# Order of the first loads and of VectorE's work in the patch embedding of an audio tower

**Trace summary.** How to read it: one execution, slowest core, us unless ns; L and a number is a source line. 1 busy time by engine, 2 the same in 40 slices (tenths; PEclk the granted TensorE clock), 3 DMA queues, 4 the chain that set the end, 5 groups by cost and what they waited for, 6 DMA issues and landing times. The chain is left out here.

```text
span 689.1 us, 10250 instructions
## 1 busy us (share of the span) xinstructions
PE 662.2 (96%) x3318; PEld 475.0 (69%) x3334; DVE 503.5 (73%) x964; ACT 231.1 (34%) x394; POOL 219.6 (32%) x226
## 2 busy tenths in 40 slices
PE   7998999999999999989999999999999999989995
PEld 3466777666667776668888896666766666657884
DVE  4869677777767777775555557768777878779986
ACT  1312223223332232334343323222222322335783
POOL 2114444444454444423454420000000000024995
PEclk9999999999999999999999999999999999999998
DMA  8602232223343222013000002434325343000001
GB/s 258 257 0 92 107 108 107 107 107 134 130 161 107 107 107 107 16 57 99 0 0 0 1 1 74 124 97 129 111 71 152 85 128 96 17 0 1 1 1 55
DMA packets 18954, 57.04 MB, mean 83 GB/s; under 512 B 3968, under 2 KB 3968, under 8 KB 18928
## 3 DMA queue, kind: packets, MB, share of 16 engines
q1 hardware_dynamic: 18928, 56.71, 25.1%
HBM read 55.78 MB, written 0.92 MB: 82 GB/s over the span
## 5 line engine op out<-in xcount | busy, mean ns | idle before, releaser
L1159 PE MATMUL bank<-xT,wring 128*128 128x448 f32 (+1 forms) x456 | 152.8, 484 | 0.6 <-ACT xT L484 0.6
L1159 PEld LDWEIGHTS bank<-xT,wring 128*128 128x128 f32 x456 | 80.0, 190 | 67.5 <-issue 66.5
L366 POOL TENSOR_TENSOR rstd<-mv,half 112x1 f32<-112x1 f32 x32 | 17.6, 549 | 261.9 <-DVE mv L665 250.5
L383 POOL TENSOR_TENSOR regB<-regB 128x512 bf16<-128x512 bf16 x48 | 55.6, 1159 | 130.5 <-DVE regB L777 130.5
L1114 PE MATMUL acc<-zT,woring 128*128 128x448 f32 x240 | 95.6, 541 | 0.0
L1114 PEld LDWEIGHTS acc<-zT,woring 128*128 128x128 f32 x240 | 43.3, 190 | 33.4 <-issue 33.4
L1171 PE MATMUL bank<-wring,xT 128*112 128x128 f32 x512 | 60.1, 275 | 1.0 <-issue 0.2
L1171 PEld LDWEIGHTS bank<-wring,xT 128*112 128x112 f32 x512 | 59.4, 180 | 0.7
L384 POOL TENSOR_TENSOR regA<-regB 128x512 bf16 (+1 forms) x48 | 55.8, 1162 | 8.3 <-POOL regB L383 7.3
L755 DVE TENSOR_TENSOR smT<-bank,clip 112x448 f32<-112x448 f32 x32 | 20.0, 625 | 46.3 <-PE bank L1092 46.3
L509 ACT ACTIVATE sm<-sm 112x28 f32<-112x28 f32 x32 | 7.2, 226 | 128.6 <-DVE sm L735 128.6
(11 more groups left out here) (164 smaller groups left out, 1278.9 us busy)
## 6 DMA issues: line engine op xcount, KB each, us to landing
wring<-wqkv SPq DMA_DIRECT2D x16, 768.0 KB, 4.7
regB<-wf SPq DMA_DIRECT2D x16, 768.0 KB, 6.3
regB<-words SPq DMA_DIRECT2D x128, 66.0 KB, 2.2
woring<-wo SPq DMA_DIRECT2D x32, 256.0 KB, 2.7
wring<-wq SPq DMA_DIRECT2D x16, 384.0 KB, 3.2
regA<-w_tok SPq DMA_DIRECT2D x4, 512.0 KB, 8.0
wrope<-wr SPq DMA_DIRECT2D x8, 256.0 KB, 4.0
regA<-x SPq DMA_DIRECT2D x4, 448.0 KB, 8.6
```

Source lines behind the costliest of these rows:

```text
L383: link(nc.gpsimd.tensor_tensor(qr[:, cc], absw[s][:, cc], qd[:, cc], ALU.add))
L1159: last = mm(dst[:, cols_], w[:, at + k * P:at + (k + 1) * P], xT[:, k, cols_], start=(k == 0), stop=(k == KD - 1))
```

**Starting point.**

- time, median of 3 runs: 688.74 us (687.85 to 691.43)
- profiled execution, its time / its span: 690.84 us / 689.1 us
- TensorE matmul busy: 662.2 us (96%)
- VectorE busy: 503.5 us (73%)
- ScalarE / GpSimd busy: 231.1 us (34%) / 219.6 us (32%)
- mean granted TensorE clock: 0.987
- DMA moved: 57.04 MB, mean 83 GB/s

**Task.**

```python
x = x[:, :n_patch * TIN, :].reshape(bsz, n_patch, TIN * F)   # 64 x 7 x 1024
x = layer_norm(x, g1, b1, EPS)
x = jnp.einsum('bpd,dh->bph', x, W) + b                      # W: 1024 x 512
h = layer_norm(x, g2, b2, EPS)
...
h = h + _L0_attn_ref(_layernorm(h, axis=-1), L0_attn_W_K, L0_attn_W_Q, L0_attn_W_V, L0_attn_W_O)
h = h + _L0_ffn_ref(_layernorm(h, axis=-1), L0_ffn_w_gate_up, L0_ffn_w_proj)
h = h + _L1_attn_ref(_layernorm(h, axis=-1), ...)
h = h + _L1_ffn_ref(_layernorm(h, axis=-1), ...)
```

**Patch.** The four weight chunks are issued behind the first patch tile and the columns, ahead of the second patch tile, and no longer behind the second. VectorE does the first tile's `patch_back` ahead of the second tile's statistics, and no longer between these and the second tile's scaling.

```diff
                 sp.dma_start(xt[0:TT, t, :], x[tok(t), :]).then_inc(x_in[t], 16)
                 if t == 0:
                     sp.dma_start(cols_s[:], cols).then_inc(cols_in, 16)
-                if t == 1:
                     for c in range(4):
                         kk = slice(2 * c, 2 * c + 2)
                         sp.dma_start(wtok[:, kk, :], w_tok[:, kk, :]).then_inc(tok_in[c], 16)
...
             patch(0, masks)
             dve.wait_ge(cols_in, 16)
-            patch(1, lambda: patch_back(0))
+            patch_back(0)
+            patch(1, lambda: None)
             patch(2, lambda: patch_back(1))
             patch(3, lambda: None)
```

**Forecast.** TensorE was taken to bound the kernel. The late second tile and VectorE's uncovered delay were summed to about 0.9 to 1.2 us of loss at the first attention: 689.6 us forecast, range 687.5 to 691.8 us.

**After the run.** New time over old: 1.0075, so slower.

The kernel after took 694.84 us (median of 7 runs, 692.85 to 696.53) against 689.24 us (7 runs, 687.85 to 691.43): a ratio of 1.0075, 95% interval 1.0056 to 1.0093, which is 3.9 to 6.4 us of 689.24. The profiled execution took 694.02 us with a span of 692.3 us. Busy times are the same as before (TensorE 662.1 us, VectorE 503.7 us, 57.04 MB moved): nothing is computed or moved in addition, so the time went into rests and into the clock. The third and fourth patch tiles stand behind the weight in the queue of both kernels; only the second changes its place.

The account below looks back on a forecast made before the run.

Parts of the forecast that it names:

- The early start: First embedding: the first tile's upper half is scaled about 0.8 us earlier, so products start near 10.2 us.
- The second tile's landing: Second tile, behind four chunks, lands near 13.9 us, is scaled near 17.2 us; TensorE goes on about 0.9 us later.
- The low clock behind the new rest: After TensorE's new rest: a second low-clock stretch would make the kernel clearly slower; chance of over 0.5% slower 0.10.
- The clock of the first embedding: First embedding's first half: 5.35 us of work at the lower clock, done by about 15.5 us at the latest.
- VectorE's slack: Up to the last normalised tile: VectorE starts the third tile's statistics 1.8 us later; 0.6 us covered, 1.2 us not.
- That TensorE never rests long again: Once TensorE takes the second patch tile, it bounds the kernel and never rests long again; no size given.

**Why the prediction was wrong.**

The main cause of the slowdown is the new place of the second patch tile in the load queue. Behind the four weight chunks it landed at 15.25 us instead of 7.99 us; TensorE rested 4.71 us for it, and the clock dropped behind the rest. By the third tile's turning TensorE was 4.09 us late, and stayed so (4.10 us at the first attention's scores). With VectorE's move alone the kernel took 690.17 us, a ratio of 1.0007 (0.9989 to 1.0024); with the issue order alone it took 696.83 us, a ratio of 1.0111 (1.0071 to 1.0152).

The 4.09 us add up from the two timelines. The second tile is turned 2.39 us later (18.60 against 16.21 us), although the first embedding starts 0.79 us earlier (10.23 against 11.02 us). The turning and its wait for scaling take 1.35 instead of 0.77 us, and the passes up to the third tile 6.28 instead of 5.16 us, 0.58 and 1.12 us more, both on the low clock.

The forecast was a loss of 0.9 to 1.2 us at the first attention. Two of its terms failed: the landing of the second tile was put too early, and the low clock behind the new rest was put at nothing in the sum.

- **The early start** was forecast near 10.2 us and came at 10.23 us. That part of the mechanism held.
- **The second tile's landing** was put near 13.9 us, one tile's transfer at the mean rate ahead of the third tile's old landing. It came at 15.25 us, 1.35 us later; the scaling ended at 18.45 us instead of 17.2 us. The direction was right and the term too small: the turning came 2.39 us later, where 0.9 us was forecast (counted from 16.4 us; before, it began at 16.21 us). The bytes ahead of a load did not set its landing that closely. By 15.25 us the queue had moved 3.77 MB, while the second tile and all that was issued ahead of it are 3.02 MB; the other 0.75 MB belong to loads issued behind it (0.52 MB, counted the same way, at the third tile's landing in the kernel before).
- **The low clock behind the new rest** was named as the way to a clearly slower kernel, but the sum held nothing for it. The drop to 0.88 and 0.78 in 15 to 25 us cost 0.58 + 1.12 = 1.70 us, more than the whole forecast loss. With products of zeros in the rest the clock stayed at 1.00 and the same stretch took 5.98 us, as before (5.93 us) and not 7.63 us. The Trainium skill ("TensorE: Matmul & The Clock Gate", section "HAM oscillation — how this bites in real kernels") describes this pattern: a wait for a transfer between two bursts of products leaves the next burst on the low clock. The trace agrees, with 4.71 us of rest.
- **The clock of the first embedding** was taken from the kernel before, as an upper bound for when its first half is done (15.5 us). It ran on the full clock (granted 1.00 in 10 to 15 us, against 0.70 before) and was done at 13.89 us. That gained nothing, as TensorE had to wait for the second tile in any case.
- **VectorE's slack** at the first attention was forecast to cover 0.6 us and to leave 1.2 us. It wasn't the limit in the kernel after: the last tile was ready at 53.87 us, 1.02 us ahead of its turning. It is the limit as soon as TensorE is early: with VectorE's move alone TensorE turned the second tile 2.17 us earlier and waited for VectorE later on, so nothing was left.
- **That TensorE never rests long again** behind the second tile was too strong: it rests 3.18 us ahead of the first softmax's transposes, before and after alike. That rest is as long in both, so it took up none of the shift.

What stays open is the rest of the time. The trace shows 4.1 us up to the first attention, which the interval of 3.9 to 6.4 us holds; its middle is 5.2 us, and the two profiled spans differ by only 3.2 us. The profiled pair is not typical in its clock: it had a mean of 0.987 before and 0.989 after, while over all executions the mean was 0.991 before (25 runs) and 0.987 after (7 runs). Counted as (1 - clock) x span, an estimate that takes idle time in as well, that is 6.4 us lost before and 9.2 us after. The profiled execution of before had two drops, near 297 and 617 us, that the one of after didn't have. Behind the 3.18 us rest the low clock lasted 3.5 us in that of before (granted 0.51 from 66.5 to 70 us) and 7 us in that of after (0.51 from 70 to 77 us). So the remaining time may be more low clock in later stretches; which of it belongs to the change was not settled.

**What to carry to other kernels.**

In a queue that is busy all the time, moving a load forward moves every load behind it back: ask of each one who waits for it, and by when. Price the rest that a late load makes together with the clock behind it, and not the rest alone. Where two engines run close to the same limit, a gain on one of them is worth at most the other's slack (here 0.6 us, of which nothing came through when VectorE's move alone made TensorE 2.17 us earlier), but a loss on either counts from the first microsecond that slack doesn't cover.

**What the runs showed of the hardware.**

Granted clock and busy time behind TensorE's rest ahead of the first softmax's transposes; first the kernel before, then the kernel after:

```profile
66.50:70.00 3.50, 3.21 (x15) 3.28 (x17) 2.88 (x6) 0.00 (x0) 0.00 (x0) 0.51 0.00 0
```

```profile
70.00:77.00 7.00, 6.34 (x30) 6.19 (x31) 3.87 (x8) 0.00 (x0) 2.19 (x2) 0.51 0.00 0
```

The same rest of 3.18 us was followed by 3.5 us at the low level (1.2 of 2.4 GHz) in one execution and by 7 us in the other, with much the same work behind it. The other four kernels had the same rest: with VectorE's move alone and with only two weight chunks ahead of the second tile the low clock lasted about 3.5 us, with the issue order alone and with products of zeros in TensorE's first rest about 7 us. The three kernels that came to the rest earliest had the short stretch and the three that came latest the long one, but no run shows why. In the first microseconds a rest of 2.24 us with transposes ahead of it was followed by the low clock (kernel before, 0.50 in 12 to 14 us). In the four kernels with VectorE's move that rest was 1.51 us, and the clock stayed at 1.00 in 10 to 15 us.

Landings were not in proportion to bytes. The second tile of the kernel after has 448 KB less ahead of it than the third tile of the kernel before, and landed only 0.21 us earlier (15.25 against 15.46 us). One execution each of three kernels with the new issue order gave 15.25, 15.67 and 15.93 us for it, and two with the old order 15.46 and 16.06 us for the third tile, so the executions scatter by more than that difference; the 1.5 us that 448 KB take at 300 GB/s is not there. The Trainium skill ("DMA: Bandwidth & Descriptors", section "Queues, rings and completion order") says that a copy is split over up to 16 engines, each of which takes its descriptors in ring order. That a copy issued behind others waits for them agrees with the landings here (7.99, 11.93 and 15.25 us with none, two and four chunks ahead).
